# Causal zeros by GpSimd selects and output layout by VectorE block transposes in an attention and feed-forward layer

## The edit

The transposed pass loses its mask matmuls; GpSimd sets the probabilities above the diagonal to zero by two selects a step, and `pv` waits for those. Two steps share bank 6. VectorE transposes that bank in blocks of 32x32 into `o_blocks`, takes the reciprocal of the sums, multiplies into `o_scaled`, and transposes blocks again into `oT`, which has the layout that the projection reads; `copy_o`, `transpose_o` and `transpose_ot` go. The rows of w_o are loaded in another order by 16 transfers on SyncE's queue in place of one on ScalarE's, and GpSimd's other work is spread over the iterations.

```diff
@@ load of w_o (SyncE; was one transfer on ScalarE's queue)
+            def load_wo(chunks):
+                for c in chunks:
+                    for j in range(REP):
+                        heads = w_o.rearrange("(c a j d) n -> c j a d n", c=C, a=2, j=REP, d=HD)[c, j]
+                        sp.dma_start(wo_raw[32 * j:32 * j + 32, c, :], heads).then_inc(wo_in, 16)
...
@@ GpSimd
+            def drop_later_keys(e):
+                p = probs[:, e % 2]
+                for diagonal in range(2):
+                    pool.wait_ge(exp_done, 3 * e + 2 + diagonal)
+                    nc.gpsimd.affine_select(out=p[:, diagonal], in_=p[:, diagonal], compare_op=ALU.is_ge, fill=0.0, base=0,
+                                            pattern=[[0, REP], [1, P]], channel_multiplier=-1).then_inc(causal, 1)
...
+            for i in range(STEPS + LAGT):
+                if LAG2 <= i < STEPS + LAG2:
+                    drop_later_keys(i - LAG2)
...
+                if i - GU_AT[0] in range(TT // 2):
+                    for tt in range(2 * (i - GU_AT[0]), 2 * (i - GU_AT[0]) + 2):
+                        nc.gpsimd.tensor_tensor(x1[:, tt, :], x1[:, tt, :], bo_rows[:, :], ALU.add).then_inc(x_bo, 1)
...
@@ TensorE, scores_t
-                    mm(bank[3 + a][:, :], KT[:, a, g, bh * T:bh * T + P], q, True, False, True)
-                    mm(bank[3 + a][:, :].rearrange("p (h c q) -> p h c q", h=2, c=2)[:, :, 0, :], identity_bf[:, :],
-                       early_queries[:, 0:2, :], False, True, True).then_inc(st_done, 1)
+                    mm(bank[3 + a][:, :], KT[:, a, g, bh * T:bh * T + P], q, True, True).then_inc(st_done, 1)
...
-                mm(bank[5][:, :], identity_bf[:, :], early_queries[:, :, :].rearrange("p h q -> p (h q)"), True, False, True)
...
@@ TensorE, pv
-                pe.wait_ge(exp_done, 3 * (s + 1))
-                if s:
-                    pe.wait_ge(o_out, s)
+                pe.wait_ge(causal, 2 * (s + 1))
+                if s and s % 2 == 0:
+                    pe.wait_ge(o_taken, s // 2)
+                at0 = s % 2 * T
...
@@ TensorE
-            def transpose_o(s):
...
-            def transpose_ot(tt):
...
@@ TensorE, transpose_maxima
-                if o_transposed[0]:
-                    pe.wait_ge(o_norm, o_transposed[0])
-                elif u == 0:
+                if u:
+                    pe.wait_ge(max_lo, u)
+                else:
...
@@ ScalarE
-            def copy_o(e):
-                act.wait_ge(pv_done, e + 1)
-                if e >= 2:
-                    act.wait_ge(o_t, e - 1)
-                nc.scalar.copy(o_cols[:, e % 2, :], bank[6][:, 0:T]).then_inc(o_out, 1)
...
@@ VectorE
-                dve.wait_ge(o_t, e + 1)
-                nc.vector.reciprocal(inv_sum[:, :, :], o[:, :, :, HD]).then_inc(sum_inv, 1)
...
+            def normalise_o(pair):
+
+                b, c = pair // C, pair % C
+                dve.wait_ge(pv_done, 2 * (pair + 1))
+                if pair:
+                    dve.wait_ge(o_divided, pair)
+                nc.vector.transpose(o_blocks[:, :, :].rearrange("p k r -> p (k r)"), bank[6][:, :]).then_inc(o_taken, 1)
+                dve.wait_ge(o_taken, pair + 1)
+                nc.vector.reciprocal(inv_sum[:, :], o_blocks[:, :, HD]).then_inc(sum_inv, 1)
+                dve.wait_ge(sum_inv, pair + 1)
+                if pair:
+                    dve.wait_ge(o_norm, pair)
+                nc.vector.tensor_tensor(o_scaled[:, :, :, :].rearrange("p q a d -> p a q d"),
+                                        o_blocks[:, :, 0:HD].rearrange("p (a q) d -> p a q d", a=2),
+                                        inv_sum[:, :].rearrange("p (a q) -> p a q", a=2).unsqueeze(3)
+                                        .to_broadcast([P, 2, T // 32, HD]), ALU.mult).then_inc(o_divided, 1)
+                dve.wait_ge(o_divided, pair + 1)
+                nc.vector.transpose(oT[:, c, b * T:(b + 1) * T],
+                                    o_scaled[:, :, :, :].rearrange("p q a d -> p (q a d)")).then_inc(o_norm, 1)
...
-                if i >= LAGT:
-                    normalise_o(i - LAGT)
+                if i >= LAGV and (i - LAGV) % 2 and i < STEPS + LAGV:
+                    normalise_o((i - LAGV) // 2)
```

More of the change, by code:

```diff
@@ L61, in layer @@
     LAG2, LAGV, LAGT = 6, 7, 8
+    PAIRS = STEPS // 2
+    BLOCKS = 2 * T // 32
     SCALE = float(HD) ** -0.5
@@ L80, in layer @@
         later_keys = keep("later_keys", [P, REP, P], BF16)
-        early_queries = keep("early_queries", [P, REP, P], BF16)
         bo_rows = keep("bo_rows", [P, D], F32)
@@ L95, in layer @@
             sb = in_turn(first)
-            o_tok = sb("o_tok", [P, TT, D], F32)
+            oT = sb("oT", [P, C, N], F32)
             with ExitStack() as attention:
@@ L113, in layer @@
                 max_rows = sb("max_rows", [UH, 2, 2, T], F32R)
-                o_cols = sb("o_cols", [P, 2, T], F32)
-                inv_sum = sb("inv_sum", [P, 2, REP], F32)
+                o_blocks = sb("o_blocks", [P, BLOCKS, 32], F32)
+                o_scaled = sb("o_scaled", [P, T // 32, 2, HD], F32)
+                inv_sum = sb("inv_sum", [P, BLOCKS], F32)
                 w_raw = sb("wqkv_raw", [P, C, QKV], F32)
@@ L166, in layer @@
         st_done, exp_done, pv_done = sem("st_done"), sem("exp_done"), sem("pv_done")
-        o_out, o_t, sum_inv, o_norm = sem("o_out"), sem("o_t"), sem("sum_inv"), sem("o_norm")
+        causal = sem("causal")
+        o_taken, sum_inv, o_divided, o_norm = sem("o_taken"), sem("sum_inv"), sem("o_divided"), sem("o_norm")
         wo_hi, wo_lo, x_bo = sem("wo_is_hi"), sem("wo_is_lo"), sem("x_bo")
-        ot_done, ot_hi, ot_lo, wo_done = sem("ot_done"), sem("ot_hi"), sem("ot_lo"), sem("wo_done")
+        ot_hi, ot_lo, wo_done = sem("ot_hi"), sem("ot_lo"), sem("wo_done")
         y_done, var_done, std_done, x1_done = sem("y_done"), sem("var_done"), sem("std_done"), sem("x1_done")
@@ L221, in ring @@
             return (5, 6, 7) if tt in (1, 2, 3) else (1, 2, 0)
-        def ot_bank(tt):
-            return 7 if tt == TT - 1 else 0
         def down_part(n):
@@ L272, in maxima @@
                                      max_rows[j:UH:2, u % 2, r, :].bitcast(F32)).then_inc(max_in, 16)
-            for u in range(STEPS // UNIT - 2):
+            def load_wo(chunks):
[3 more added lines that the diff above has]
+                        sp.dma_start(wo_raw[32 * j:32 * j + 32, c, :], heads).then_inc(wo_in, 16)
+            for u in range(STEPS // UNIT - 3):
                 maxima(u)
             sp.wait_ge(stack_t, TR * TT)
+            load_wo((0, 1))
+            maxima(STEPS // UNIT - 3)
+            load_wo((2, 3))
             def weights(t, slot):
@@ L310, in _ @@
             nc.gpsimd.memset(later_keys[:, :, :], 0.0).then_inc(zeroed, 1)
-            nc.gpsimd.memset(early_queries[:, :, :], 0.0).then_inc(zeroed, 1)
-            pool.wait_ge(zeroed, 4)
+            pool.wait_ge(zeroed, 3)
             for m in (identity, identity_bf):
@@ L315, in _ @@
                                         pattern=[[-1, P]], channel_multiplier=1).then_inc(consts, 1)
[L316 to L319, removed]
+            nc.gpsimd.affine_select(out=later_keys[:, :, :], in_=later_keys[:, :, :], compare_op=ALU.is_ge, fill=MASKED,
+                                    base=0, pattern=[[0, REP], [-1, P]], channel_multiplier=1).then_inc(consts, 1)
             nc.gpsimd.memset(q_stack[:, :, :, EXTRA:W4], 0.0).then_inc(consts, 1)
@@ L325, in _ @@
             nc.gpsimd.memset(v_ones[:, :, :, HD:2 * HD], 1.0).then_inc(consts, 1)
+            pool.wait_ge(consts, 8)
+            nc.gpsimd.memset(KT[W4:P, 0, :, :].bitcast(F32), 0.0).then_inc(consts, 1)
             pool.wait_ge(consts, 9)
-            nc.gpsimd.memset(KT[W4:P, 0, :, :].bitcast(F32), 0.0).then_inc(consts, 1)
+            nc.gpsimd.memset(KT[0:W4, 1, :, :].bitcast(F32), 0.0).then_inc(consts, 1)
             pool.wait_ge(consts, 10)
-            nc.gpsimd.memset(KT[0:W4, 1, :, :].bitcast(F32), 0.0).then_inc(consts, 1)
-            pool.wait_ge(consts, 11)
             def stack_lo(tt):
@@ L342, in stack_lo @@
                                         k_stack[:, par, :, 0:HD], ALU.subtract).then_inc(k_lo, 1)
-            for tt in range(TT):
-                stack_lo(tt)
[L346 to L350, removed]
-            for c in range(C):
-                pool.wait_ge(wo_hi, c + 1)
-                nc.gpsimd.tensor_tensor(wol[:, c, :], wo_raw[:, c, :], woh[:, c, :].bitcast(F32),
-                                        ALU.subtract).then_inc(wo_lo, 1)
@@ new lines, in _ @@
+            for tt in range(TTH):
+                stack_lo(tt)
+            for c in range(C):
+                pool.wait_ge(x_hi, C + 1 + c + 1)
+                nc.gpsimd.tensor_tensor(xl[:, c, :], x_raw[:, c, :], xh[:, c, :].bitcast(F32),
+                                        ALU.subtract).then_inc(x2_lo, 1)
+            for i in range(STEPS + LAGT):
```

(80 more changed lines are left out.)

## The computation

```python
def attn(x, Wq, bq, Wk, bk, Wv, bv, Wo, bo):
    q, k, v = heads(x @ Wq + bq), heads(x @ Wk + bk), heads(x @ Wv + bv)
    k, v = jnp.repeat(k, 4, axis=1), jnp.repeat(v, 4, axis=1)
    scores = jnp.einsum('bhqd,bhkd->bhqk', q, k) / np.sqrt(16)
    scores = scores + causal_mask            # -inf above the diagonal
    out = jnp.einsum('bhqk,bhkd->bhqd', softmax(scores), v)
    return out.transpose(0, 2, 1, 3).reshape(b, t, d) @ Wo + bo

def ffn(x, w_gate, w_up, w_down):            # inner width 1376
    xf = x / 128
    inter = silu(xf @ w_gate.T) * (xf @ w_up.T)
    inter_q = trunc(clip(inter * 128, -128, 127))
    return trunc(clip((inter_q @ w_down.T) * 128, -128, 127))

x = layernorm(x + attn(x, ...))
x = layernorm(x + ffn(x, ...))
```

## Where the time went without the edit

| what | value |
|---|---|
| median of 3 runs | 379.03 us (378.67 to 379.21) |
| span of the profiled execution, first to last instruction | 376.8 us |
| busy: TensorE (PE), its weight loads (PEld) | 362.8 us (96%), 281.0 us (75%) |
| busy: VectorE (DVE), ScalarE (ACT), GpSimd (POOL) | 221.3, 173.1, 87.4 us |
| mean granted TensorE clock | 0.995 |
| chain that ended last | PE 90%, DVE 4%, DMA 2% |
| DVE in 60 to 76 us and in 76 to 92 us | busy 11.60 and 11.69 of 16 us |
| one steady step: `transpose_o` at 153.32 and again at 156.82 us | 3.50 us |
| GpSimd select (set-up of the mask), 128x512 bf16 | 634 ns |
| GpSimd add of `bo_rows` to x, 128x512 | 1301 ns, x8 |

### One profiled run, no edit

How to read it: one execution, slowest core, us unless ns; L and a number is a source line. 1 busy time by engine, 2 the same in 40 slices (tenths; PEclk the granted TensorE clock), 3 DMA queues, 4 the chain that set the end, 5 groups by cost and what they waited for, 6 DMA issues and landing times.

```text
span 376.8 us, 6131 instructions
## 1 busy us (share of the span) xinstructions
PE 362.8 (96%) x2267; PEld 281.0 (75%) x2288; DVE 221.3 (59%) x462; ACT 173.1 (46%) x313; POOL 87.4 (23%) x74
## 2 busy tenths in 40 slices
PE   7998999999999999999999999999999999999993
PEld 4886866677766766667777788888888888888882
DVE  3778676777447685753558755434533543456666
ACT  5567435566345756693443443224343432223332
POOL 9715320000011001594000132244443223000000
PEclk9999999999999999999999999999999999999997
DMA  7500000000000095000000052222012200001012
GB/s 260 201 0 0 2 4 6 0 5 2 5 0 5 0 312 198 6 3 3 2 0 0 2 169 86 83 83 81 26 60 83 83 0 0 2 0 50 36 56 83
DMA packets 8921, 18.82 MB, mean 50 GB/s; under 512 B 960, under 2 KB 2240, under 8 KB 8896
## 3 DMA queue, kind: packets, MB, share of 16 engines
q1 hardware_dynamic: 7328, 15.34, 11.7%
q10 hardware_dynamic: 1568, 3.15, 2.5%
HBM read 16.12 MB, written 2.10 MB: 48 GB/s over the span
## 4 chain that ended last, share of the span: by engine, by line
PE 90%; DVE 4%; DMA 2%; ACT 1%; issue 1%; SPq 1%; DVEq 0%
PE bank L385 80%; PE bank L434 5%; PE bank L523 3%; DMA wqkv_raw<-w_qkv 1%; DMA QT<-max_rows 1%; PE bank L542 1%; PE bank L568 1%; DVE qkv_rows L903 1%; SPq L271 1%; PE bank L479 0%; DVE stats L1091 0%; DVE y L1089 0%; DVE neg_max L925 0%; DVE mag L1037 0%; DVE q_int L1086 0%
## 5 line engine op out<-in xcount | busy, mean ns | idle before, releaser
L385 PE MATMUL bank<-x1T_hi,gate_up_hi 128*128 128x512 f32 x176 | 68.7, 390 | 0.6 <-issue 0.6
L385 PE MATMUL bank<-x1T_hi,gate_up_lo 128*128 128x512 f32 x176 | 68.5, 389 | 0.0
L385 PE MATMUL bank<-x1T_lo,gate_up_hi 128*128 128x512 f32 x176 | 68.5, 389 | 0.0
L751 ACT ACTIVATE probs<-bank 128x512 f32<-128x512 f32 x96 | 50.4, 598 | 38.7 <-PE bank L385 38.6
L1048 DVE TENSOR_TENSOR val<-silu_g,bank 128x512 f32<-128x512 f32 x22 | 15.1, 687 | 60.1 <-PE bank L385 58.1
L385 PE MATMUL bank<-QT,KT 128*128 128x256 f32 (+1 forms) x128 | 44.4, 419 | 0.5 <-DMA QT<-max_rows 0.5
L933 DVE TENSOR_REDUCE neg_max<-bank 128x2 f32<-128x512 f32 x64 | 40.9, 678 | 2.3 <-PE bank L385 2.3
L364 POOL TENSOR_TENSOR gate_up_lo<-gate_up_raw,gate_up_hi 128x1024 fp32r<-128x1024 f32 x11 | 27.2, 2482 | 63.2 <-ACT gate_up_hi L762 63.2
L833 ACT ACTIVATE sign<-val 128x512 bf16<-128x512 f32 x22 | 13.9, 631 | 60.2 <-DVE val L1048 60.2
L385 PE MATMUL bank<-KT,QT 128*128 128x512 f32 (+1 forms) x128 | 39.6, 409 | 1.3 <-DVE qkv_rows L903 1.3
L385 PEld LDWEIGHTS bank<-x1T_hi,gate_up_hi 128*128 128x128 f32 x176 | 33.0, 188 | 7.6 <-issue 1.0
(11 more groups left out here) (109 smaller groups left out, 641.6 us busy)
## 6 DMA issues: line engine op xcount, KB each, us to landing
gate_up_raw<-w_gate_up SPq DMA_DIRECT2D x11, 512.0 KB, 3.5
w_down_raw<-w_down SPq DMA_DIRECT2D x11, 256.0 KB, 3.8
x<-x_tok ACTq DMA_DIRECT2D x1, 2048.0 KB, 12.5
out<-y SPq DMA_DIRECT2D x8, 256.0 KB, 2.0
wqkv_raw<-w_qkv SPq DMA_DIRECT2D x4, 384.0 KB, 5.0
xT_raw<-xT SPq DMA_DIRECT2D x1, 1024.0 KB, 4.9
wo_raw<-w_o ACTq DMA_DIRECT2D x1, 1024.0 KB, 5.2
xT_raw<-xT SPq DMA_DIRECT2D x4, 128.0 KB, 5.1
```

The costliest lines, as they stand in the source:

```text
L385: return nc.tensor.matmul(out, lhsT, rhs, start=start, stop=stop, skip_group_check=shared)
L751: nc.scalar.activation(dst, src, ACT.Exp, scale=SCALE).then_inc(exp_done, 1)
```

## Measured

The edit cost 2.2% of the run time.

The changed kernel takes 387.44 us (387.27 to 388.94, 4 runs) beside 379.12 us before; the ratio is 1.0224 (95% interval 1.0207 to 1.0240). The forecast was 358.5 us.

The account below looks back on a forecast made before the run. The prediction took TensorE, inside attention its instruction stream, to bound the kernel, with VectorE taking over in steps with maxima. Gains of 13 + 6 + 3 - 1.5, about 20.5 us, gave 358.5 us, range 351 to 367.

Parts of the forecast that it names:

- the sum: Whole kernel: 13 + 6 + 3 - 1.5, about 20.5 us gained, giving 358.5 us.
- TensorE's saving: Steady attention step: TensorE's time falls from 3.5 to about 2.6 us, 0.87 us a step, 28 us over 32.
- 0.6 for the mask matmuls: Transposed scores in a steady step: without mask matmuls, TensorE's 1.35 us falls to about 0.70, saving some 0.6 us.
- 0.27 for the output's transposes: Steady attention step: the two TensorE transposes of the attention output, 0.27 us, go away.
- VectorE's new limit: Attention steps with maxima: VectorE needs about 3.0 us a step and takes over from TensorE as the limit.
- 1.8 us of new work a pair of steps: VectorE, per pair of steps: two block transposes, reciprocal and multiply take some 1.8 us, against 2 x 0.5 us now.
- the rival by which each would take 2.2 us: VectorE block transposes at 2.2 us each: 13 pairs lose 29 us, kernel near 399 us; slower in all given 0.07.
- the 26 steps that still compute row maxima: Attention steps limited by VectorE: each gains about 0.5 us, 13 us in all.
- 6 us for the last eight iterations: Last eight attention iterations, without maxima: TensorE's saving stands in full, 6 us.
- 3 for the projection's transposes: Ahead of the output projection: removing 32 TensorE transposes saves 3 us.
- 1.5 lost to GpSimd: Where GpSimd also adds bias to x, its selects may hold the probabilities back 1 to 2 us; summed as -1.5.

## Looking back

### Why the prediction was wrong

**The main cause was not in the sum.** The change also reloads the output projection's weights w_o, in the row order that the block transposes leave, by 16 transfers of 64 KB on SyncE's queue. Each reads two runs of 16 rows, so that the outermost dimension of its source is 2. The prediction put this at nothing without a reason; its sum spoke only of matmuls, VectorE and GpSimd. With those 16 transfers kept and only the two runs of rows made one (plain rows), the kernel took 373.61 us instead of 387.44: 13.8 us, more than the whole 8.3 us by which the change is slower. Four transfers over all partitions, again with a source in two parts, took 387.69 us; four transfers that read four runs each, but with the rows outermost, took 373.84 us. While w_o runs alone the 16 DMA engines show a mean share of 0.13, about two of 16, and 51 GB/s; with w_o in two wide transfers, rows outermost, and the loads around it in flight, the DMA moved 286 to 308 GB/s from 135 to 145 us. The Trainium skill, in "DMA: Bandwidth & Descriptors", section "Why a DMA increments its semaphore by 16 and not by 1", says that a transfer uses as many DMA engines, up to 16, as divide the slowest dimension longer than one on both of its sides; for a source dimension of 2 that is two engines, and the trace's 0.13 agrees.

The load is not all that was missed. With plain rows the kernel gains 5.4 us (373.61 beside 378.97 us before), where 20.5 were forecast, so the terms that the sum did have were some 15 us too large.

**How 20 us of slow transfer became 14 us of span.** At 51 GB/s the 1 MB of w_o takes some 20 us. The row maxima of steps 20 to 23 (steps are counted from 0, by their first row-maxima reduction) go out on the same queue between the two halves of w_o, and landed so late that TensorE stood 7.9 us. ScalarE, which splits w_o ahead of the next exponentials in its program, stood 8.6 us, and TensorE 4.5 us more behind those exponentials. After the two stops TensorE's clock fell to 0.50 and 0.51. The steps 26 to 31 took 33.1 us; with plain rows they took 18.9, and before 18.5. So the GpSimd and VectorE work is not what made them long.

**TensorE's saving: right in kind, too large.** The prediction gave 0.87 us a step, 0.6 for the mask matmuls and 0.27 for the output's transposes. The transposed scores fell from 1.35 to 0.86 us, 0.49 us; with the selects alone the step went from 3.50 to 3.02 us, and in the changed kernel a step in which TensorE waits for nothing takes 2.76 us. So the transposes' 0.27 us was right, and 0.6 us was too much for the mask.

**VectorE's new limit: right in size.** 1.8 us of new work a pair of steps was forecast from rates, 1.84 measured. The two block transposes took 0.71 and 0.45 us on average, so the rival by which each would take 2.2 us did not come. A pair of steps with nothing else in it takes 5.95 to 6.46 us instead of 7.06 to 7.14, and VectorE is busy 5.41 to 6.15 us of it (4.68 to 5.44 before). TensorE's two steps without a wait would take 5.52 us (2 x 2.76), so the two engines are close, and VectorE is the slower by a little.

**What the 26 steps gain: wrong.** The prediction gave 0.5 us to each of the 26 steps that still compute row maxima, 13 us in all. From step 8 to step 26 the changed kernel gains 3.4 us (84.5 to 81.1). Only three of the nine pairs of steps there are free of other work, and they gain 0.7 to 1.1 us each, 2.5 in all; the six in which the next batch is projected, stacked and transposed gain 0.9 us together. In those six TensorE is idle 8.5 us, where it was idle 1.3 before: it waits for row maxima that come behind VectorE's new work, or for the stacks that VectorE copies.

**The last steps: too large.** 6 us for the last eight iterations, 3 for the projection's transposes and 1.5 lost to GpSimd were forecast, 7.5 us in all; from step 31 to the first gate matmul the kernel with plain rows gains 2.4 us (46.5 to 44.1). GpSimd's adds of the bias to x hold the selects up, and TensorE waits 3.5 us for them, where 1 to 2 us were forecast; nor is the chain TensorE's any longer when the attention ends: for 11 us it runs through ScalarE and VectorE, and TensorE waits 1.9 us there for VectorE's layer norm. The feed-forward part takes 169.1 us in all kernels.

**The halves.** With the selects alone the kernel took 369.29 us, with the transposes alone and w_o in one transfer 373.71 us, with both and w_o read with its rows outermost, in one to 16 transfers, 371.6 to 374.1 us. The transposes save TensorE work, but once the selects have made TensorE's step short, they put VectorE in the way: from step 8 to 26 the selects alone gain 6.6 us, the transposes alone 1.6, both 3.4.

Left open in part: one 1 MB transfer on ScalarE's queue (374.12 us) is 2.5 us slower than two on SyncE's (371.58 us). In the profiled executions step 26 to 27 takes 7.12 us with the one and 4.61 with the two: TensorE waits 1.5 us for the row maxima against 0.2, and then its clock is 0.50 from 144 to 146 us, where it stays at 1.00 with the two. Why the row maxima land later there is not shown.

### What to carry to other kernels

A change of layout drags its loads with it: read every transfer of the diff as a term of the sum, and look at the outermost dimension of its source as well as that of its tile. A slow load costs twice where short, urgent transfers stand behind it in the same queue and where an in-order engine waits for its data ahead of urgent work. Two savings that lean on different engines don't add when the first moves the limit to the engine that the second loads.

### What the runs showed of the hardware

A GpSimd select of 128x512 takes 0.65 us in f32, as the one in bf16 took 0.63 us before:

```profile
L354 POOL TENSOR_SCALAR_AFFINE_SELECT probs<-probs 128x512 f32<-128x512 f32 x64 | 39.9, 648 | 66.9 <-ACT probs L733 66.9
```

VectorE's multiply of two tiles in SBUF takes 0.42 us in the steady steps, but 1.59 us beside a GpSimd subtraction that ran from 202.69 to 205.27 us. Timelines of the changed kernel, GpSimd and VectorE:

```profile
202.69 2.58 POOL L383 TENSOR_TENSOR gate_up_lo<-gate_up_raw,gate_up_hi 128x1024 fp32r<-128x1024 f32 x1
```

```profile
203.67 0.26 DVE L926 RECIPROCAL inv_sum<-o_blocks 128x16 f32<-128x16 f32 x1
203.96 1.59 DVE L930 TENSOR_TENSOR o_scaled<-o_blocks,inv_sum 128x256 f32<-128x256 f32 x1
205.59 0.45 DVE L935 STREAM_TRANSPOSE oT<-o_scaled 128x256 f32<-128x256 f32 x1
```

The multiply ends 0.28 us after the subtraction does. The reciprocal, which reads one tile, ran inside the subtraction and kept its time; the block transpose started behind it. Where the multiply starts first, it is GpSimd that takes longer. In the run with two wide transfers of w_o the subtraction below took 1.55 us beside a multiply of the usual 0.42; another of its kind, which started ahead of the multiply, took 1.28:

```profile
142.24 0.42 DVE L929 TENSOR_TENSOR o_scaled<-o_blocks,inv_sum 128x256 f32<-128x256 f32 x1
```

```profile
142.25 1.55 POOL L370 TENSOR_TENSOR wo_lo<-wo_raw,wo_hi 128x512 fp32r<-128x512 f32 x1
...
148.43 1.28 POOL L370 TENSOR_TENSOR wo_lo<-wo_raw,wo_hi 128x512 fp32r<-128x512 f32 x1
```

The Trainium skill, in "GPSIMD Engine Reference", section "1. Specifications", states that GpSimd shares its SBUF interfaces with VectorE, and that there is contention with VectorE's instructions that have two inputs in SBUF; these rows agree, and no run here took the subtraction away from beside the multiply.
